# A channel-attention stage in fp32: pooled terms added by VectorE, main output terms ahead of the attention weights, tail taps divided anew

## The chip, the cores and the metric

The kernel runs on the 8 cores of one Trainium2 chip. Each core computes one of 8 images (192 channels, 32x32 pixels) with the same program and its own copy of the weights; the cores exchange nothing. The metric is the time of one execution in microseconds of device time, that of the slowest core.

## What is computed

Two layers stand behind one another, each added to its input. The first is a Swin window-attention block with an MLP. The second, which the change touches, is a channel attention with convolutions (the reference, cut to what matters here):

```python
xn  = layernorm_over_channels(groupnorm(x))
qkv = dwconv3x3(einsum("bchw,oc->bohw", xn, w_qkv))
q, k, v = split(qkv)                       # 8 heads of 24 channels, N = 1024 pixels
qn, kn  = q / norm(q), k / norm(k)         # over the pixels
attn = relu(einsum("bhcn,bhdn->bhcd", qn, kn) * temperature)
LP = relu(resize(pool(v_chunk, s)))        # s = 1, 3, 5, 7 for four chunks of 48 channels
HP = concat(dwconv3x3(v[:72]), dwconv5x5(v[72:144]), dwconv7x7(v[144:]))    # each with a bias
out = 24 ** -0.5 * einsum("bhcd,bhdn->bhcn", attn, v) + qn * HP + LP
x = x + einsum("bchw,oc->bohw", out, w_proj)
```

## The kernel before

**Names.** Channels 0 to 127 ("main") lie on the partitions with 1024 pixels in a row; the 64 others ("tail") lie folded, both halves of the image on 128 partitions with 512 pixels. `hf` is a half of the image (16 rows). PE is TensorE, DVE VectorE, ACT ScalarE, POOL GpSimd, SP the engine that issues the DMAs. Every engine has its instructions in a fixed order, written out by hand, and waits on semaphores. `Banks` assigns the 8 PSUM banks to uses in a fixed rotation: `claim` waits until the bank's previous use was read, `filled`/`wait_full` and `freed`/`wait_taken` tell of a full and of a read bank.

**The stage.** From about 125 us on the second layer's convolutions and its attention run together:

- The 3x3 convolution of q and k (18 taps each) is on VectorE, that of k's and q's tails (`KQ`) on ScalarE (products) and POOL (additions, L575), that of v on TensorE with diagonal weights (`cv`).
- The tail of HP is a convolution with 49 taps, divided over three engines. `V_TAPS` = 22 taps are on VectorE: `tail_tap`, L1507 to 1527, alternating between two sums in PSUM, each `SCALAR_TENSOR_TENSOR` reading `vtp` in SBUF and the sum in PSUM. `N_G` = 13 are made as products by ScalarE (`product`, L1207) in a ring of four buffers and added by POOL into `hpt[2]` (L585, each addition waiting for the one before). The 14 others, `T_TAPS`, are on TensorE (`tail_taps`, L838, bank use `tt`), 4 small matmuls a tap. After POOL's fifth addition it raises the squared norms to the power -1/2 (`inv`).
- The main part of HP: inner taps on TensorE (`inner_taps`, `P_INNER`: 2 before the edge taps, 3 within the q/k products) into the banks `hp`, four on VectorE (`inner_tap`, L1544 to 1561), and eight edge taps of channels 64 to 127 on TensorE from a copy made by DMA (`edge_taps`), which ScalarE turns into `eb`. VectorE's second inner tap, L1559, adds `eb`.
- Pooling: `pool_values` transposes v and multiplies with the pooling matrix; VectorE makes `pooled` from it (L1580 to 1585). `spread_pooled` and `spread_tail` multiply with `up_m`; ScalarE's Relu of that is `lpr0` (main) and `lpr1` (tail), which lie in the tile `hn`.
- `gram`, L868, transposes k and q in 8 blocks (bank uses `qkt`), ScalarE copies each (`tok`, in the page `qk_tokens`), and TensorE forms the channel-by-channel products. From these VectorE makes the attention weights `a0`, `a1` (`attention_weights`, L1564 to 1577). `weigh_projection` multiplies them with the output projection on TensorE, and ScalarE scales the result into `gtu`, `gt_tail` and `tail_w` (in the page `gt_main`, `gt_tail`, `tail_weights`).

**The end.** `outputs`, L918, has four groups of products that sum up in the same three banks `y`: pooled terms (`wps` with `lpr0`), weighed values (`gtu` with v), main terms (`wps` with `hpd` = qn * HP), and tail terms (`tail_w` with `tails`, in which VectorE has added `lpr1`). Each group is two matmuls of 128x512 and two of 64x512. A matmul in fp32 stands as two records in the trace. Then VectorE adds x (L1628, L1631) and SP stores.

**What sets the order on VectorE.** `POOL_AT` = 10 tail taps, then `pooled`; taps up to `SQUARES_AT` = 14, then the wait for ScalarE's three sums of squares (L1588); the other taps; the inner taps; the attention weights, which wait for `gram`; then for each half `hpd` = bank `hp` + `hpd` (L1609) and `hpd` = hpd * inv * q (L1611); then the tail: + `hpt[2]` (L1615), * invq * q (L1619), + `lpr1` (L1624).

**What sets it on ScalarE.** Squares of q, k, kq with products 0 and 1 between them, products 2 to 5, the edge sums, products 6 and 7, then for each block of `gram` a copy and a product, q's tail and the inverse norms, and only then the three Relus and the scalings.

Of the kernel before, what the change touches and what calls it, by code (L numbers as in the profile page):

```python
# [26 lines left out]
HT = N // 2  # L27
# [18 lines left out]
V_TAPS, N_G = 22, 13  # L46
# [161 lines left out]
def swin_and_channel_attention(nc, x, first_in, wqkv_in_d, w1_in_d, wl_in_d, late_in, wp1_in, pool_in, up_in, chmask_in, y):  # L208
    ctx = ExitStack()
    with ctx:  # L210
# [185 lines left out]
        taps_i, hp_ready = sem("hp_taps"), sem("hp_sums_ready")  # L396
# [51 lines left out]
        SQUARES_AT, POOL_AT, WEIGHTS_AFTER = 14, 10, 3  # L448
# [143 lines left out]
        def _(pe):  # L592
# [226 lines left out]
            def inner_taps(hp, taps, stop=False):  # L819
# [7 lines left out]
                return last  # L827
# [40 lines left out]
            def gram(hp):  # L868
# [5 lines left out]
                for b in range(9):  # L874
# [7 lines left out]
                    if b in GRAM_INNER:  # L882
                        k = INNER_FIRST + GRAM_INNER.index(b)
                        last = inner_taps(hp, (k,))
                        if k == len(P_INNER) - 1:
                            last.then_inc(hp_ready, 1)
# [31 lines left out]
            def outputs():  # L918


                y0, yt = [ps.claim(pe, ("y", hf)) for hf in HALVES], ps.bank(("y", "tail"))

                def add(weight, src, ready, start=False, stop=False):
                    for hf in HALVES:
                        pe.wait_ge(*ready(hf))
                        last = mm(y0[hf][:, :], weight(hf)[:, 0:C0], src(hf), start=start, stop=stop)
                        if stop:
                            last.then_inc(ps.filled(("y", hf)), 1)

                def add_tail(weight, src, start=False, stop=False):  # L930
                    for hf in HALVES:
                        last = mm(yt[64 * hf:64 * hf + 64, :], weight(hf), src(hf), start=start, stop=stop)
                    return last

                def inside(parts, hf):
                    return parts[:, 2 + HR * hf:2 + HR * hf + HR, 2:2 + W]

                tail_terms = lambda hf: tail_w[:, hf, :], lambda hf: tails[:, hf, :]
                terms = lambda hf: wps[:, 0, :], lambda hf: hpd[:, HR * hf:HR * hf + HR, :]
                pooled_terms = lambda hf: wps[:, 0, :], lambda hf: lpr0[:, HT * hf:HT * hf + HT]  # L940
                ready = lambda hf: (ps.freed(("lp", 0, hf)), ps.place[("lp", 0, hf)][1] + 1)
                add(*pooled_terms, ready, start=True)
                ps.claim(pe, ("y", "tail"))
                add_tail(lambda hf: wps[:, 0, C0:C], pooled_terms[1], start=True)
                pe.wait_ge(gt_ready, 4)
                add(lambda hf: gtu[:, :], lambda hf: inside(vv, hf), lambda hf: (gt_ready, 4))
                add_tail(lambda hf: gt_tail[:, :], lambda hf: inside(vv, hf))
                add(*terms, lambda hf: (crpe_ready, 1 + hf))
                add_tail(lambda hf: wps[:, 0, C0:C], terms[1])
                pe.wait_ge(s_tailw, 2)  # L950
                add(*tail_terms, lambda hf: (crpe_ready, 3 + hf), stop=True)
                add_tail(lambda hf: tail_w[:, hf, C0:C], tail_terms[1], stop=True).then_inc(ps.filled(("y", "tail")), 1)
# [796 lines left out]
```

## Time and profile before

| | us |
|---|---|
| median of 3 runs | 192.39 (191.52 to 193.02) |
| the profiled execution | 193.32 |
| its span, first to last instruction of the slowest core, 3 | 190.2 (all cores: 188.2 to 190.2) |
| TensorE busy | 172.0 (91%) |
| VectorE busy | 139.1 (73%) |
| ScalarE busy | 101.9 (54%) |
| GpSimd (POOL) busy | 78.3 (41%) |

The span is that of one core; the time of an execution is some 3 us longer than it. All times of the trace below are counted from the first instruction of the core. The duration of an operation in the trace contains what it waits for once it is with its engine; the idle time ahead of it, in brackets, is what its engine waited before that, with the releaser.

### The profile page before, as it was taken

To read this page: it belongs to the slowest core of one execution; us is meant where nothing else is said; L and a number is where in the kernel's file an instruction comes from. 1 tells how busy PE (TensorE), PEld (TensorE's weight loads), DVE (VectorE), ACT (ScalarE), POOL (GpSimd) and SP (SyncE) were. 2 spreads that over 40 slices of the span, in tenths; PEclk is the share of its full clock that TensorE was granted. 3 is DMA by queue.
4 is the path that set the end of the run, shared out by engine and by line. 5 is a ranking of instruction groups with operands and counts; after the bars stand their busy time and mean duration, and the time that the engine had idled before them with its cause. 6 is when DMAs were issued, how large, how long until landed. Compare 5 with 4: busy or idle time off the path is not lost.

```text
span 189.9 us, 3842 instructions; the slowest of 8 cores (188.2 to 190.2 us)
## 1 busy us (share of the span) xinstructions
PE 172.0 (91%) x1454; PEld 126.2 (66%) x1454; DVE 139.1 (73%) x327; ACT 101.9 (54%) x212; POOL 78.3 (41%) x144
## 2 busy tenths in 40 slices
PE   0199899999999999999999789999999998999991
PEld 0198797789789988887898578874367333664220
DVE  0537956399988899697854838999999699939123
ACT  0086464527974968151003463679996977785000
POOL 8010599940803030006102700007997989970000
PEclk9999966999999999999999999999999999999998
DMA  4999100000000000000000000020219400000005
GB/s 135 287 319 306 45 5 0 5 0 3 3 0 3 0 3 0 0 2 0 0 3 0 0 0 0 3 66 3 59 40 203 98 3 2 0 0 0 0 0 166
DMA packets 2627, 8.38 MB, mean 44 GB/s; under 512 B 393, under 2 KB 542, under 8 KB 2610
## 3 DMA queue, kind: packets, MB, share of 16 engines
q1 hardware_dynamic: 2610, 8.15, 15.6%
q8 instruction: 11, 0.18, 0.4%
q14 instruction: 6, 0.05, 0.1%
HBM read 5.17 MB, written 0.79 MB: 31 GB/s over the span
## 4 chain that ended last, share of the span: by engine, by line
PE 78%; ACT 7%; DVE 7%; DMA 3%; issue 1%; POOL 1%; DVEq 0%; ACTq 0%
PE bank L594 70%; DMA X<-in_x 3%; PE bank L671 2%; PE bank L737 2%; DVE gst_n L1279 1%; DVE bst L1314 1%; PE bank L880 1%; ACT v_tokens L1018 1%; ACT nrm L1015 1%; PE bank L657 1%; DVE nc_tail L1341 1%; ACT hp L1207 1%; DVE image L1504 1%; DVE nc_lower L1341 1%; ACT q_tail L1018 1%
## 5 line engine op out<-in xcount | busy, mean ns | idle before, releaser
L594 PE MATMUL bank<-first_constants 128*128 128x128 f32 x108 | 15.3, 297 | 8.6 <-DMA first_constants<-in_first 8.6
L594 PEld LDWEIGHTS bank<-first_constants 128*128 128x128 f32 x108 | 13.9, 207 | 8.7 <-DMA first_constants<-in_first 8.6
L524 POOL TENSOR_TENSOR rs<-ve,neg_half 128x2 f32<-128x2 f32 x12 | 8.5, 705 | 25.5 <-DVE ve L1308 25.1
L575 POOL TENSOR_TENSOR image<-image,h 128x512 f32<-128x512 f32 x8 | 10.0, 1270 | 21.2 <-ACT h L1175 21.2
L1526 DVE SCALAR_TENSOR_TENSOR bank<-vt_padded,first_constants,bank 128x512 f32<-128x512 f32 x19 | 12.8, 744 | 0.0
L1097 ACT ACTIVATE hid<-bank,bias 128x512 f32<-128x512 f32 x12 | 8.1, 684 | 8.3 <-PE bank L594 8.1
L1504 DVE SCALAR_TENSOR_TENSOR image<-raw,first_constants,image 128x512 f32<-128x512 f32 x16 | 10.9, 745 | 0.1
L1015 ACT ACTIVATE h<-X,gnb,grs 128x512 f32<-128x512 f32 x2 | 1.5, 806 | 15.9 <-POOL gnb L517 15.9
L575 POOL TENSOR_TENSOR image<-image,hp 128x512 f32<-128x512 f32 x8 | 10.0, 1272 | 0.0
L585 POOL TENSOR_TENSOR hp_tail<-hp_tail,h 128x512 f32<-128x512 f32 x7 | 9.1, 1299 | 0.7
L594 PE MATMUL bank<-both,w1s 128*128 128x512 f32 x24 | 9.3, 390 | 0.0
L1504 DVE SCALAR_TENSOR_TENSOR bank<-raw,first_constants,bank 128x512 f32<-128x512 f32 x14 | 9.3, 751 | 0.0
L515 POOL TENSOR_TENSOR grs<-gve,neg_half 128x2 f32<-128x2 f32 x2 | 1.4, 707 | 18.0 <-DVE gve L1299 18.0
L1421 DVE TENSOR_TENSOR hid_lower<-hid,hid_upper 128x512 fp32r<-128x512 f32 x12 | 8.3, 693 | 0.4
L585 POOL TENSOR_TENSOR hp_tail<-hp_tail,hp 128x512 f32<-128x512 f32 x6 | 7.9, 1317 | 0.9 <-ACT hp L1207 0.2
L594 PE MATMUL bank<-raw_v,diag_v 64*64 64x512 f32 x36 | 7.9, 588 | 0.0
L594 PE MATMUL bank<-raw_v_swapped,diag_v 64*64 64x512 f32 x36 | 7.9, 588 | 0.0
L1385 DVE TENSOR_REDUCE mx<-bank 128x8 f32<-128x512 f32 x8 | 5.5, 685 | 3.3 <-PE bank L594 3.3
L594 PE MATMUL bank<-nc_tail,wls 128*128 128x512 f32 x20 | 7.8, 391 | 0.0
L594 PE MATMUL bank<-up,w1s 128*128 128x512 f32 x24 | 7.5, 395 | 0.0
L1279 DVE BATCH_NORM_STATS2 gst_n<-X 128x6 f32<-128x512 f32 (+1 forms) x4 | 2.5, 676 | 6.7 <-DMA X<-in_x 6.7
L594 PE MATMUL bank<-nc_upper,wls 128*128 128x512 f32 x20 | 6.4, 402 | 0.9 <-DVE nc_tail L1341 0.9
(278 smaller groups left out, 532.8 us busy)
## 6 DMA issues: line engine op xcount, KB each, us to landing
late_constants<-in_late SPq DMA_DIRECT2D x1, 996.0 KB
w_in<-in_w SPq DMA_DIRECT2D x1, 768.0 KB, 10.2
wqkv_in<-in_wqkv SPq DMA_DIRECT2D x1, 704.0 KB, 7.8
wl_in<-in_wl SPq DMA_DIRECT2D x1, 640.0 KB, 14.1
v_edges<-v_padded SPq DMA_DIRECT2D x2, 315.0 KB, 5.3
v_edges<-v_padded SPq DMA_DIRECT2D x2, 288.0 KB, 3.7
X<-in_x SPq DMA_DIRECT2D x1, 512.0 KB, 5.9
out_y<-X SPq DMA_DIRECT2D x2, 256.0 KB, 2.1
```

The costliest lines, as they stand in the source:

```text
L524: chain.done(gp.tensor_tensor(rs[:, h, own], ve[:, h, own], neg_half[:, own], ALU.pow))
L575: gp.tensor_tensor(dst, dst, image(products[n % RING]), ALU.add).then_inc(taps_kq, 1)
L585: gp.tensor_tensor(acc, acc, products[n % RING], ALU.add).then_inc(products_added, 1)
L594: return pe.matmul(dst, lhsT, rhs, start=start, stop=stop, skip_group_check=True)
L671: last = pe.transpose(both[kt][0:n, 128 * blk:128 * blk + 128], src[:, hf, blk, cols], ident)
L737: last = pe.transpose(bank[:, cols], sp[:, h, r, cols], ident)
L1097: act.activation(hid[:, n % GELU_RING, :], ps.wait_full(act, step)[:, :], ACT.Gelu, bias=bias[:, 4 + m:5 + m]).then_inc(ps.freed(step), 1)
L1279: chain.done(dve.bn_stats(gst_n[0:n, k, j, :], src[:, HT * j:HT * j + HT]))
L1385: chain.done(dve.tensor_reduce(mx[:, h, r, :], bank, AX_X, ALU.max))
L1421: dve.tensor_tensor(hidl[:, h, m, :], own, hidu[:, h, m, :].bitcast(F32), ALU.subtract).then_inc(hidl_ready, 1)
L1504: op = dve.scalar_tensor_tensor(dst, pix, vec[:, col:col + 1], acc, ALU.mult, ALU.add)
L1526: op = dve.scalar_tensor_tensor(dst, pix, w, acc, ALU.mult, ALU.add)
```

## The change

1. `V_TAPS` 22 becomes 25, `N_G` 13 becomes 14, so TensorE keeps 10 of the 49 tail taps instead of 14. `POOL_AT` becomes 12 and `SQUARES_AT` 15.
2. `spread_pooled` moves ahead of the edge taps and `spread_tail` ahead of `gram`; ScalarE's Relus move with them: those of `lpr0` ahead of the last square, that of `lpr1` behind the edge sums. The rotation of the banks 1 and 5 follows.
3. VectorE adds `lpr0` to `hpd` itself, and the group of pooled terms goes.
4. The main terms come first among the output products, with the banks 6 and 7, ahead of `weigh_projection`; the weighed values come last. On VectorE `attention_weights` comes behind both halves of `hpd`.

```diff
-V_TAPS, N_G = 22, 13
+V_TAPS, N_G = 25, 14
...
-        ps.add((1, 5), [("vt", j) for j in range(4)] + [("qkt", b) for b in range(8)] + [("lp", 0, 0), ("lp", 0, 1), ("lp", 1)])
+        ps.add((1, 5), [("vt", j) for j in range(4)] + [("lp", 0, 0), ("lp", 0, 1), ("lp", 1)] + [("qkt", b) for b in range(8)])
...
-        ps.add((4, 5, 1), [("y", 0), ("y", 1), ("y", "tail")])
+        ps.add((6, 7, 5), [("y", 0), ("y", 1), ("y", "tail")])
...
-        SQUARES_AT, POOL_AT, WEIGHTS_AFTER = 14, 10, 3
+        SQUARES_AT, POOL_AT = 15, 12
...
             inner_taps(hp, range(INNER_FIRST))
+            spread_pooled()
             sums = ps.claim(pe, ("edges",))
             pe.wait_ge(edges_copied, 64)
             edge_taps(hp, sums)
+            spread_tail()
             gram(hp)
-            spread_pooled()
-            spread_tail()
+            y0 = [ps.claim(pe, ("y", hf)) for hf in HALVES]
+            add(*terms, lambda hf: (crpe_ready, 1 + hf), start=True)
             weigh_projection()
-            outputs()
+            yt = ps.claim(pe, ("y", "tail"))
+            add_tail(lambda hf: wps[:, 0, C0:C], terms[1], start=True)
+            pe.wait_ge(s_tailw, 2)
+            pe.wait_ge(gt_ready, 4)
+            add(*tail_terms, lambda hf: (crpe_ready, 3 + hf))
+            add_tail(lambda hf: tail_w[:, hf, C0:C], tail_terms[1])
+            add(lambda hf: gtu[:, :], lambda hf: inside(vv, hf), stop=True)
+            add_tail(lambda hf: gt_tail[:, :], lambda hf: inside(vv, hf), stop=True).then_inc(ps.filled(("y", "tail")), 1)
...
             products_to(2)
+            for hf in HALVES:
+                use = ("lp", 0, hf)
+                act.activation(lpr0[:, HT * hf:HT * hf + HT], ps.wait_full(act, use)[:, :], ACT.Relu).then_inc(ps.freed(use), 1)
             square(2, KQ, taps_kq, 16)
...
-                if k == WEIGHTS_AFTER:
-                    attention_weights()
...
-                dve.scalar_tensor_tensor(hpd[:, rows, :], hpd[:, rows, :], inv[:, 0:1], img[Q0][:, rows, :], ALU.mult, ALU.mult).then_inc(crpe_ready, 1)
+                if hf == 0:
+                    dve.wait_ge(inv_ready, 1)
+                chain.done(dve.scalar_tensor_tensor(hpd[:, rows, :], hpd[:, rows, :], inv[:, 0:1], img[Q0][:, rows, :], ALU.mult, ALU.mult))
+                ps.wait_taken(dve, ("lp", 0, hf))
+                chain.wait()
+                dve.tensor_tensor(hpd[:, rows, :], hpd[:, rows, :], image(lpr0[:, HT * hf:HT * hf + HT]), ALU.add).then_inc(crpe_ready, 1)
+            attention_weights()
```

**How the instructions move.** In the following, L numbers of after are those of the changed kernel, in which the same code stands 5 to 12 lines from where it was. TensorE, from the last block of `gram` on (`qk_tokens`: q/k products; `up_m`: spreading; `late_constants,a`: the weighed projection), before:

```order
L594 MATMUL bank<-qk_tokens 128x72
L594 MATMUL bank<-up_m,pooled 128x512 x2
L594 MATMUL bank<-up_m,pooled 64x512 x2
L594 MATMUL bank<-late_constants,a 128x192 x2
L594 MATMUL bank<-late_constants,a 64x192 x4
L594 MATMUL bank<-hn,late_constants 128x512 x2
L594 MATMUL bank<-hn,late_constants 64x512 x2
L594 MATMUL bank<-v_padded,gt_main 128x512 x2
L594 MATMUL bank<-v_padded,gt_tail 64x512 x2
L594 MATMUL bank<-hp_vector,late_constants 128x512 x2
L594 MATMUL bank<-hp_vector,late_constants 64x512 x2
L594 MATMUL bank<-tails,tail_weights 128x512 x2
```

and after:

```order
L594 MATMUL bank<-qk_tokens 128x72
L594 MATMUL bank<-hp_vector,late_constants 128x512 x2
L594 MATMUL bank<-late_constants,a 128x192 x2
L594 MATMUL bank<-late_constants,a 64x192 x4
L594 MATMUL bank<-hp_vector,late_constants 64x512 x2
L594 MATMUL bank<-tails,tail_weights 128x512 x2
L594 MATMUL bank<-tails,tail_weights 64x512 x2
L594 MATMUL bank<-v_padded,gt_main 128x512 x2
L594 MATMUL bank<-v_padded,gt_tail 64x512 x2
```

The pooled group (`hn,late_constants`) is gone, and the main terms (`hp_vector`) stand on both sides of the weighed projection. VectorE, from the last inner taps on (`hp_vector` is `hpd`, `hn` holds `lpr0` and `lpr1`), before:

```order
L1561 SCALAR_TENSOR_TENSOR hp_vector<-v_padded,first_constants,bank 128x512 x2
L1567 TENSOR_SCALAR rq<-inv,first_constants 128x1
L1568 TENSOR_SCALAR rq<-inv,first_constants 128x1
L1572 SCALAR_TENSOR_TENSOR a<-bank,rq,late_constants 128x144
L1573 SCALAR_TENSOR_TENSOR a<-bank,rq,late_constants 64x72
L1575 TENSOR_SCALAR a<-a 128x144
L1577 TENSOR_SCALAR a<-a 64x72
L1609 TENSOR_TENSOR hp_vector<-bank,hp_vector 128x512
L1611 SCALAR_TENSOR_TENSOR hp_vector<-hp_vector,inv,image 128x512
```

and after:

```order
L1552 SCALAR_TENSOR_TENSOR hp_vector<-v_padded,first_constants,bank 128x512 x2
L1597 TENSOR_TENSOR hp_vector<-bank,hp_vector 128x512
L1601 SCALAR_TENSOR_TENSOR hp_vector<-hp_vector,inv,image 128x512
L1604 TENSOR_TENSOR hp_vector<-hp_vector,hn 128x512
L1597 TENSOR_TENSOR hp_vector<-bank,hp_vector 128x512
L1601 SCALAR_TENSOR_TENSOR hp_vector<-hp_vector,inv,image 128x512
L1604 TENSOR_TENSOR hp_vector<-hp_vector,hn 128x512
L1558 TENSOR_SCALAR rq<-inv,first_constants 128x1
L1559 TENSOR_SCALAR rq<-inv,first_constants 128x1
L1563 SCALAR_TENSOR_TENSOR a<-bank,rq,late_constants 128x144
```

The six operations on `hpd`, two of them new, stand ahead of the attention weights. ScalarE, between product 1 and the copies for `gram`, after (`image` to `raw`: a square; `vt_padded`: products; `hn`: the Relus):

```order
L1198 ACTIVATE h<-vt_padded,first_constants 128x512
L1229 ACTIVATE hn<-bank 128x512 x2
L1112 ACTIVATE raw,ssq<-image 128x32x32
L1198 ACTIVATE hp<-vt_padded,first_constants 128x512 x2
L1198 ACTIVATE h<-vt_padded,first_constants 128x512 x2
L1006 ACTIVATE edge_sums<-bank,first_constants 64x512
L1233 ACTIVATE hn<-bank 128x512
```

Before, neither `hn` row stood there; both followed the inverse norms behind `gram`.

## Rows read from the trace of the kernel before

**Rows 1.** Chain of waits: start us, us, what

```profile
171.55 14.51 PE bank L594 x48
```

**Rows 2.** Timeline of TensorE, 137 to 186: start, us, engine line op, out<-in, shapes

```profile
137.83 0.38 PE L594 MATMUL bank<-vt_padded,diag_tail 64*64 64x256 f32 x1
...
144.08 0.33 PE L859 MATMUL bank<-first_constants,hp_vector 128*128 128x128 f32 x1
...
151.00 7.15 PE L594 MATMUL bank<-v_edges,diag_edges 128*64 128x512 f32 x32
158.09 0.55 PE L880 MATMUL bank<-first_constants,image 128*128 128x128 f32 x3
...
164.88 0.60 PE L594 MATMUL bank<-v_swapped,diag_inner 64*64 64x512 f32 x2
...
169.24 1.93 PE L594 MATMUL bank<-up_m,pooled 84*128 84x512 f32 x4
...
172.56 1.73 PE L594 MATMUL bank<-late_constants,a 128*128 128x192 f32 x12
174.21 2.99 PE L594 MATMUL bank<-hn,late_constants 128*128 128x512 f32 x8
...
183.04 2.99 PE L594 MATMUL bank<-tails,tail_weights 128*128 128x512 f32 x8
```

**Rows 3.** Timeline of VectorE, 149 to 177

```profile
149.18 0.35 DVE L1580 COPY pooled<-bank 84x192 f32<-84x192 f32 x1 [2.66 <-PE bank L594]
...
150.03 1.08 DVE L1585 TENSOR_TENSOR pooled<-pooled,chmask 84x192 f32<-84x192 f32 x1
...
153.74 4.69 DVE L1526 SCALAR_TENSOR_TENSOR bank<-vt_padded,first_constants,bank 128x512 f32<-128x512 f32 x7
...
160.64 1.42 DVE L1559 SCALAR_TENSOR_TENSOR bank<-v_padded,first_constants,edge_sums 128x512 f32<-128x512 f32 x1
...
165.91 0.20 DVE L1567 TENSOR_SCALAR rq<-inv,first_constants 128x1 f32<-128x1 f32 x1
...
169.44 0.37 DVE L1572 SCALAR_TENSOR_TENSOR a<-bank,rq,late_constants 128x144 f32<-128x144 f32 x1 [3.20 <-PE bank L594]
...
171.39 0.75 DVE L1611 SCALAR_TENSOR_TENSOR hp_vector<-hp_vector,inv,image 128x512 f32<-128x512 f32 x1
...
173.45 0.69 DVE L1615 TENSOR_TENSOR hp_tail<-hp_tail 128x512 f32<-128x512 f32 x1
...
175.12 1.40 DVE L1624 TENSOR_TENSOR tails<-hp_tail,hn 64x512 f32<-64x512 f32 x2
```

**Rows 4.** Timeline of GpSimd (POOL), three of its additions

```profile
149.62 1.28 POOL L575 TENSOR_TENSOR image<-image,hp 128x512 f32<-128x512 f32 x1
...
160.22 1.27 POOL L585 TENSOR_TENSOR hp_tail<-hp_tail,hp 128x512 f32<-128x512 f32 x1
...
161.64 1.54 POOL L585 TENSOR_TENSOR hp_tail<-hp_tail,hp 128x512 f32<-128x512 f32 x1
```

**Rows 5.** Source line L585: durations ns min/median/max, first and last start

```profile
L585 POOL TENSOR_TENSOR hp_tail<-hp_tail,h x7: 1276/1279/1398, 150.9 to 169.0; 128x512 f32<-128x512 f32 x7
```

**Rows 6.** Timeline of ScalarE, 152 to 176

```profile
152.00 1.08 ACT L1121 ACTIVATE raw<-image 128x1024 f32<-128x1024 f32 x1
...
158.20 0.68 ACT L1015 ACTIVATE edge_sums<-bank,first_constants 64x512 f32<-64x512 f32 x1 [2.55 <-PE bank L594]
...
170.90 1.08 ACT L1255 ACTIVATE hn<-bank 128x512 f32<-128x512 f32 x2
...
174.40 0.86 ACT L1015 ACTIVATE tail_weights<-bank,rk_tail 64x192 f32<-64x192 f32 x2 [1.13 <-PE bank L594]
...
175.55 0.31 ACT L1015 ACTIVATE gt_tail<-bank,inv 128x64 f32<-128x64 f32 x1
```

**Rows 7.** Windows of core 7: busy us of each engine, granted clock, DMA

```profile
96.00:103.00 7.00, 7.00 (x36) 7.00 (x36) 1.72 (x6) 1.52 (x2) 1.27 (x6) 0.51 0.00 0
...
107.00:120.00 13.00, 11.14 (x68) 9.35 (x69) 8.73 (x23) 6.99 (x17) 2.41 (x8) 1.00 0.00 0
```

More of the change, by code:

```diff
@@ L826, in inner_taps @@
                             last = mm(hp[hf][out:out + C1, :], dn[own, hf, k, :], src[own, dy:dy + HR, dx:dx + W], start=(k == 0), stop=False)
-                return last
+                        if k == len(P_INNER) - 1:
+                            last.then_inc(ps.filled(("hp", hf)), 1)
             def edge_taps(hp, sums):
@@ L883, in gram @@
                         k = INNER_FIRST + GRAM_INNER.index(b)
[L884 to L886 removed]
+                        inner_taps(hp, (k,))
                     if b >= 1:
@@ L916, in spread_tail, with add @@
                 last.then_inc(ps.filled(("lp", 1)), 1)
[L918 to L924, printed above, removed]
+            def add(weight, src, ready=None, start=False, stop=False):
+                for hf in HALVES:
+                    if ready:
                         pe.wait_ge(*ready(hf))
[L926 to L952, printed above, removed]
@@ new lines, in add, with add_tail, inside @@
+                    last = mm(y0[hf][:, :], weight(hf)[:, 0:C0], src(hf), start=start, stop=stop)
+                    if stop:
+                        last.then_inc(ps.filled(("y", hf)), 1)
+            def add_tail(weight, src, start=False, stop=False):
+                for hf in HALVES:
+                    last = mm(yt[64 * hf:64 * hf + 64, :], weight(hf), src(hf), start=start, stop=stop)
+                return last
+            def inside(parts, hf):
+                return parts[:, 2 + HR * hf:2 + HR * hf + HR, 2:2 + W]
@@ L1235, in _ @@
             products_to(2)
+            for hf in HALVES:
+                use = ("lp", 0, hf)
+                act.activation(lpr0[:, HT * hf:HT * hf + HT], ps.wait_full(act, use)[:, :], ACT.Relu).then_inc(ps.freed(use), 1)
             square(2, KQ, taps_kq, 16)
@@ L1238, in _ @@
             affine(eb[C1:C0, :, :], image(ps.wait_full(act, ("edges",))[0:C1, :]), 1.0, vec[C1:C0, V_HB:V_HB + 1]).then_inc(ps.freed(("edges",)), 1)
+            act.activation(lpr1[:, :], ps.wait_full(act, ("lp", 1))[:, :], ACT.Relu).then_inc(ps.freed(("lp", 1)), 1)
             products_to(8)
@@ L1252, in _ @@
                 copy(rk2[own, :], inv[0:64, 2:3]).then_inc(shift_ready, 1)
-            for hf in HALVES:
-                use = ("lp", 0, hf)
-                act.activation(lpr0[:, HT * hf:HT * hf + HT], ps.wait_full(act, use)[:, :], ACT.Relu).then_inc(ps.freed(use), 1)
-            act.activation(lpr1[:, :], ps.wait_full(act, ("lp", 1))[:, :], ACT.Relu).then_inc(ps.freed(("lp", 1)), 1)
             act.wait_ge(shift_ready, 4)
@@ L1605, in _ @@
                 use = ("hp", hf)
-                bank = ps.bank(use)
-                dve.wait_ge(hp_ready, 1)
+                bank = ps.wait_full(dve, use)
                 dve.wait_ge(taps_i, 2 * NV_INNER)
```

4 lines of the change are left out of this document (3 added, 1 removed).

## The prediction

> **What bounds the kernel now.** I read the chain of waits first, from its end. Its last long piece is TensorE without a stop, 14.51 us from 171.55, and then one VectorE addition and the store [rows 1]. So at the end TensorE's own row of products sets the time, and what is taken out of it there is worth its full length, as long as its operands are in time. Then I read TensorE's timeline backwards from 186.0: tail terms at 183.04, ahead of them the main attention terms and the weighed values, the pooled terms at 174.21, the weighed projection at 172.56, the pooled spreading at 169.24, the q/k products from 158.09, the edge taps at 151.00, the transposes for pooling at 144.08, the tail taps at 137.83 [rows 2]. Between 137.8 and 169 it waits little. VectorE waits 2.66 us for the pooled products at 149.18 and 3.20 us for the q/k products at 169.44, and nowhere else before the end [rows 3]. So it has some 5 us of slack, and the change spends it. POOL is adding products at 149.62 [rows 4] and goes on to 170.27: 13 additions of the tail's products, the first at 150.9 and the last at 169.0 [rows 5]. ScalarE waits at several places [rows 6].
>
> **What one row says about two engines.** VectorE's L1559 takes 1.42 us, while operations of its size take 0.74 to 0.75 (L1611) [rows 3]. It is the only 512-wide one in that stretch that reads two tensors in SBUF (v_padded and edge_sums); the taps read one and a PSUM bank. POOL's addition of that moment ends at 161.49, and L1559's last 0.75 us begin at 161.3. The next POOL addition takes 1.54 instead of 1.28 us [rows 4]. L1585 (pooled times chmask, both in SBUF, 84x192) takes 1.08 us, three times as long as the neighbouring copy of its size with 0.35, and ends 0.2 us behind the POOL addition of 149.62 [rows 3, 4]. So here a VectorE operation with two SBUF inputs waits until about 0.17 us before the end of POOL's addition, and the next POOL addition waits for it. The change adds two such operations (hpd + lpr0, both in SBUF) and moves two others, L1611, to a time at which POOL is still adding. In the kernel before, both L1611 stand at 171.39 and later, behind POOL's last addition [rows 3, 5].
>
> **The change, part by part** (times of the profiled core; "earlier" and "later" against its own rows).
>
> 1. Four tail taps fewer on TensorE. 14 taps take 144.08 - 137.83 = 6.25 us [rows 2], of which 0.2 is the end of the last one: 0.43 a tap, 4 x 0.43 = 1.73 us. The transposes begin at 142.35, the pooled products end at 147.4, POOL's and ScalarE's next steps come as much earlier. The four diagonals that POOL no longer builds are early work beside a busy TensorE: nothing.
> 2. Three taps more on VectorE at 0.66 us (153.74, 7 in 4.69 us with the last one's tail [rows 3]). Two are put ahead of the pooled step: 12 taps end at 147.8, and the copy waits no more. The multiplication L1585 asks at 148.6, is let in as POOL's addition ends (149.62 + 1.28 - 1.73 = 149.17), and `pooled` is there at 149.4.
> 3. Spreading moved ahead of the edge taps. TensorE ends its inner taps at 151.00 - 1.73 = 149.27 and begins spreading at 149.5. The pair costs 1.93 us (169.24 [rows 2]), so the edge taps begin at 151.4, 0.4 later than before. Their copies had landed by 151.00, as no wait stands ahead of that row. Then 7.15 us and the tail's spreading, 172.56 - 171.55 = 1.0 us [rows 1, 2]: the q/k products begin at 159.5 (1.4 later), end their inner taps at 166.8, and end at 170.6 (169.24 - 0.1 + 1.4).
> 4. ScalarE. Between product 1 and the last square (152.00 - 1.73 = 150.3) stand now the two Relus (1.08 us for two, 170.90 [rows 6]), the second waiting for the second spreading at 151.4. The square runs from 152.0, product 2 at 153.05 (the row before has it at 153.04). VectorE, which asks for the squares after 15 taps at 151.3, waits until 153.2: 1.9 us. That wait is the slack of the pooled copy, moved. Product 6 comes behind the edge sums (158.20 + 0.4) and the third Relu at 160.9, so POOL's seventh addition begins 0.7 later than 160.22.
> 5. VectorE behind the wait. Ten taps are left from 153.3 where eight were left from 153.74: 1.31 - 0.44 = 0.9 later. L1559 waits for POOL again, and the inner taps end at 165.91 + 0.75 = 166.7. Six operations follow. With 0.69 each (171.39 to 173.45 is three) they would take 4.2 us, 166.8 to 171.0. With POOL adding they don't. POOL's additions depend on one another, start to start 1.42 us (160.22, 161.64), so the eleventh to fourteenth run from about 166.9 on. The first L1611 asks at 167.5 and gets in at 168.0 (0.5 waited); the addition behind it finds POOL's next in front and waits 0.9; the second L1611 0.3; the last addition 0.9. Sum 2.6 to 2.7: the second half is ready at 173.8, POOL's last addition ends at 173.3.
> 6. The attention weights come behind that. The q/k products, ready at 170.6, no longer hold them up: the two scalings 0.35, then 1.2 us as from 169.44: a_ready at 175.3. The new group of main attention terms fills 2 us of the time ahead, the rest TensorE stands idle: 0.5 before its first half, 1.8 before its second, 0.5 before the weights.
> 7. Weighed projection 174.21 - 172.56 = 1.65, to 177.0, then two tail products of the main terms 1.0, to 178.0. ScalarE's four scalings, begun 1.84 behind the start of the projection, end at 177.2 + 1.46 = 178.7 (174.40 to 175.86 [rows 6]). The pooled terms of 174.21 hid them before; with those gone, 0.7 us shows. VectorE's tail chain, 3.1 us from 173.45 to 176.52 [rows 3], goes from 175.3 to 178.4 and is just in time.
> 8. The pooled group (2.99, row 174.21) is gone. Two groups stand behind the wait: 178.75 + 2 x 2.99 less their overlap of 0.07 = 184.7, against 186.03.
>
> Sum against the row of TensorE: -1.73 (taps), -2.99 (pooled group), -0.38 (the wait ahead of the tail's spreading, which had the Relus in front), and +0.25 (waiting for `pooled`), +2.8 (idle before weights), +0.7 (scalings): -1.35. The profiled execution took 193.32 us (span 190.2 and 3.1 around it) and would be 192.0. The runs' median is 192.39, 0.93 less, so the forecast is 192.39 - 1.35 = 191.0.
>
> **Bounds of the unknown.** What the four new meetings of VectorE with POOL cost is not in the trace as a series. Below it is nothing (the 0.75 of L1611 alone). Above it is 1.3 for each, a whole addition, 5.1 us. I take the order of grants as rows 3 and 4 show them once each, because both single meetings fit it to 0.05 us: 2.65.
>
> **A rule against the change.** L1559 got in 0.17 us before POOL's record ended. The Trainium skill, SBUF — State Buffer, section "Who interferes with whom", says that a VectorE instruction with two SBUF inputs contends with a GpSimd one that reads SBUF, and that the first has the shared pair for its whole instruction. By the rule, with whole records, each of the four waits would be about 0.17 longer and the time 191.7; by the row it is 191.0.
>
> **The rivals.**
> - *No meeting that counts* (0.10). If the new additions are not held, VectorE is ready at 171.0, the weights at 172.6, TensorE stands idle less than 0.2 us there, and the two last groups begin at 176.05: 4.1 us earlier, 188.3. For it: the projection and the products would close up. Against it: L1559 and L1585, on a like pair of operands.
> - *One meeting fewer* (0.15). POOL's last addition begins at 172.0, the last VectorE addition asks at 172.2. If POOL is a step ahead (product 6 sooner, or a shorter record), that wait of 0.9 is gone: 190.1.
> - *One more, or whole records* (0.15): +0.9: 191.9. POOL then ends later too, and the tail chain, which waits for all 14 additions, has 0.4 us of room only.
> - *The clock falls* (0.10), the case on the slow side. TensorE would be idle some 3.5 us between 170.6 and 178.8, in four pieces. On core 7 the granted clock was 0.51 from 96 to 103, after which it was 1.00 again [rows 7]: 1.2 instead of 2.4 GHz, with 128x2 products and fillers as the work there. If the same seven microseconds fell on 175.4 to 182.4, 3.4 us of work would be lost, less 0.3 for the idle piece in it: 192.39 - 1.35 + 3.1 = 194.1. It makes the change slower than before from 1.35 us of full-speed work under the half clock on, and by over 1% from 3.3 us on. Against it, in part: core 7 was busy for 11.14 of the 13 us from 107 to 120 and held 1.00; 170.6 to 178.8 would be thinner, with 4.7 of 8.2 us.
> - *The walk as above* (0.50): 190.0 to 192.0, 191.0 in the middle.
>
> **How the numbers follow.** A measurement of this kernel tells a difference of about 1% (1.9 us) from none: the bound is 190.5. A third of the walk's half lies under it (0.17), all of the first rival (0.10), two thirds of the second (0.10): faster 0.37. Slower by over 1% is over 194.3: half of the clock's case, 0.05. The rest, 0.58, is within 1%. The range leaves out most of the first rival's lower half and the clock's case: 188.4 to 193.0.
>
> **What would show it.** In the changed kernel's trace: the transposes for pooling 1.7 us earlier; a VectorE wait of about 1.9 us ahead of the scaling of the squares; the two hpd + lpr0 additions with 1.5 us or so each instead of 0.69, and the first L1611-like one over 1.0; TensorE idle 1.5 to 2 us ahead of the second half of its main terms; 0.7 us ahead of the tail terms for ScalarE. It is wrong if these additions take 0.69 us, or if TensorE waits for the tail chain rather than the scalings.

## The result and the profile after

The changed kernel took 195.28 us (median of 4 executions, 192.99 to 195.64), the kernel before 192.08 beside it (191.52 to 193.02): the ratio is 1.014, 95% interval 1.009 to 1.020. It is slower by 1.4%, and 191.0 with its range was wrong. Timed once more (e11_again, 10 executions) it took 193.65 us (192.83 to 195.35), ratio 1.007 (1.004 to 1.011). Both figures are right: as shown below, its executions are of two kinds, and the two sets hold them in different shares. Where a set holds an execution with one die slower than the other, or one more than 1.5% above its fastest (one in e1, four in e2, one in e3, two in e10, three of the kernel before), its median counts it and its ratio leaves it out.

The profiled execution took 195.36 us. The first thing to read is the list of cores, span and mean granted clock:

```profile
core 0: 190.9 us, clock 0.982
core 1: 191.1 us, clock 0.973
core 2: 189.3 us, clock 0.985
core 3: 193.4 us, clock 0.963
core 4: 191.4 us, clock 0.973
core 5: 189.8 us, clock 0.985
core 6: 189.5 us, clock 0.985
core 7: 189.7 us, clock 0.985
```

Four cores are at 189.3 to 189.8, within the 188.2 to 190.2 of the kernel before. Core 3 is 3.6 to 4.1 us longer than these four, at the lowest clock, and the time is that of the slowest core. TensorE's timeline on core 3 (start, us, the operation, and in brackets the idle time ahead with its releaser):

```profile
150.90 3.00 PE L594 MATMUL bank<-up_m,pooled 84*128 84x512 f32 x4 [1.68 <-DVE pooled L1576]
153.83 9.45 PE L594 MATMUL bank<-v_edges,diag_edges 128*64 128x512 f32 x32
163.11 1.03 PE L594 MATMUL bank<-up_m,pooled 84*64 84x512 f32 x4
...
178.21 1.12 PE L594 MATMUL bank<-hp_vector,late_constants 128*128 128x512 f32 x2 [1.60 <-DVE hp_vector L1604]
```

and the same engine on core 6, which is undisturbed:

```profile
150.06 1.98 PE L594 MATMUL bank<-up_m,pooled 84*128 84x512 f32 x4 [1.66 <-DVE pooled L1576]
151.97 7.16 PE L594 MATMUL bank<-v_edges,diag_edges 128*64 128x512 f32 x32
158.95 1.04 PE L594 MATMUL bank<-up_m,pooled 84*64 84x512 f32 x4
...
171.62 1.10 PE L594 MATMUL bank<-hp_vector,late_constants 128*128 128x512 f32 x2 [0.46 <-DVE hp_vector L1597]
174.32 1.12 PE L594 MATMUL bank<-hp_vector,late_constants 128*128 128x512 f32 x2 [1.61 <-DVE hp_vector L1604]
175.98 1.70 PE L594 MATMUL bank<-late_constants,a 128*128 128x192 f32 x12 [0.54 <-DVE a L1568]
...
179.35 2.96 PE L594 MATMUL bank<-tails,tail_weights 128*128 128x512 f32 x8 [0.81 <-ACT gt_tail L1006]
...
184.20 1.10 PE L594 MATMUL bank<-v_padded,gt_tail 128*64 128x512 f32 x4
```

Two things are to be seen. On both cores TensorE stands idle twice where it had not before: 1.66 to 1.68 us ahead of the spreading, where 0.25 was forecast, and 1.6 us ahead of the second half of the main terms, where 1.8 was forecast. And behind the first gap the same work takes 3.00 + 9.45 us on core 3 and 1.98 + 7.16 on core 6: 3.3 us for nothing but the clock, as the windows of core 3 show (busy us of PE, PEld, DVE, ACT, POOL, then the granted clock, DMA):

```profile
151.70:158.50 6.80, 6.80 (x15) 1.82 (x15) 4.03 (x8) 4.70 (x8) 2.44 (x3) 0.50 0.00 0
158.60:190.00 31.40, 26.97 (x142) 12.27 (x138) 22.70 (x35) 13.36 (x29) 14.66 (x12) 1.00 0.03 11
```

In the first of these stretches TensorE is busy without a stop, at 1.2 instead of 2.4 GHz. What it did ahead of the fall is wait for `pooled`. On core 4 the fall comes at the second gap instead (window of that core, same columns; on core 6 the same stretch has 1.00):

```profile
174.10:177.40 3.30, 2.67 (x5) 1.54 (x6) 2.91 (x9) 0.00 (x0) 0.03 (x1) 0.50 0.00 0
```

Cores 0, 1 and 4 fell there, and have 190.9, 191.1 and 191.4 us. From the start of the second half to the end of the last product they take 11.60, 12.46 and 12.46 us, the five others 10.98. So three cores lost 0.6 to 1.5 us at the second gap, one lost 3.3 at the first, and four nothing.

The cause of the first gap is in the rows of VectorE and POOL on core 6. VectorE:

```profile
147.50 0.34 DVE L1571 COPY pooled<-bank 84x192 f32<-84x192 f32 x1
...
148.32 1.68 DVE L1576 TENSOR_TENSOR pooled<-pooled,chmask 84x192 f32<-84x192 f32 x1
...
168.08 1.16 DVE L1601 SCALAR_TENSOR_TENSOR hp_vector<-hp_vector,inv,image 128x512 f32<-128x512 f32 x1
169.34 1.58 DVE L1604 TENSOR_TENSOR hp_vector<-hp_vector,hn 128x512 f32<-128x512 f32 x1
...
171.55 1.05 DVE L1601 SCALAR_TENSOR_TENSOR hp_vector<-hp_vector,inv,image 128x512 f32<-128x512 f32 x1
172.70 1.56 DVE L1604 TENSOR_TENSOR hp_vector<-hp_vector,hn 128x512 f32<-128x512 f32 x1
```

POOL (two additions that end at 148.56, and the first of the tail, which starts right behind them):

```profile
146.06 2.50 POOL L575 TENSOR_TENSOR image<-image,hp 128x512 f32<-128x512 f32 x2
148.53 1.26 POOL L585 TENSOR_TENSOR hp_tail<-hp_tail,h 128x512 f32<-128x512 f32 x1
```

The multiplication by `chmask` (L1576, 84x192, two SBUF inputs) opened at 148.32, 0.24 us ahead of the end of POOL's addition. POOL's next one, which doesn't depend on the one before it, went first, and the multiplication ended 0.21 behind that: 1.68 us, against 1.08 for the same operation in [rows 3], where it opened 0.87 ahead of the end of the addition of 149.62 [rows 4] and went first. That POOL went first is read from these times. In the two profiles of the changed kernel the multiplication took 1.66 to 1.71 us on all sixteen cores.

**Two kinds of executions.** In the two profiles of the changed kernel, a core that fell behind the first gap has a mean clock of 0.963 and a span of 192.3 us or more. Of the 14 executions of the changed kernel seven have such a core (mean clock 0.963 or 0.964), and took 194.20 to 195.64 us; the other seven took 192.83 to 193.84. The first set had three of four, the second four of ten. In executions that were not profiled the place of the fall is inferred from that clock and span, and a fall on a core that is ahead of the others can stay unseen: in e2 below, core 0 fell there with a mean clock of 0.977 and a span of 188.3.

### The profile page after: what moved, and what is told of

It reads as the page before. It is cut to its first block, busy times and chain, and to the rows that moved or that the text cites. A ratio compares the mean times of both kernels' runs of the same rounds, so it can differ in the third digit from the quotient of the medians.

```text
span 193.4 us, 3768 instructions; the slowest of 8 cores (189.3 to 193.4 us)
## 1 busy us (share of the span) xinstructions
PE 171.2 (89%) x1414; PEld 125.1 (65%) x1414; DVE 145.0 (75%) x332; ACT 102.5 (53%) x213; POOL 78.9 (41%) x141
## 4 chain that ended last, share of the span: by engine, by line
PE 60%; DVE 25%; ACT 4%; issue 4%; DMA 4%; POOL 1%; DVEq 0%; SPq 0%; ACTq 0%
PE bank L594 53%; DVE image L1495 5%; DVE bank L1495 5%; DMA X<-in_x 4%; DVE bank L1517 3%; PE bank L671 2%; PE bank L737 2%; DVE bst L1305 1%; DVE hp_vector L1601 1%; DVE pooled L1576 1%; ACT nrm L1006 1%; DVE hp_vector L1604 1%; PE bank L657 1%; DVE bank L1493 1%; DVE hp_vector L1597 1%
## 5 line engine op out<-in xcount | busy, mean ns | idle before, releaser
L1517 DVE SCALAR_TENSOR_TENSOR bank<-vt_padded,first_constants,bank 128x512 f32<-128x512 f32 x22 | 14.8, 746 | 0.0
L585 POOL TENSOR_TENSOR hp_tail<-hp_tail,hp 128x512 f32<-128x512 f32 x6 | 7.9, 1317 | 8.0 <-ACT hp L1198 7.4
L585 POOL TENSOR_TENSOR hp_tail<-hp_tail,h 128x512 f32<-128x512 f32 x8 | 10.7, 1339 | 0.9
L594 PE MATMUL bank<-v_edges,diag_edges 128*64 128x512 f32 x32 | 9.4, 756 | 0.0
```

The lines of the kernel that those rows point to most:

```text
L585: gp.tensor_tensor(acc, acc, products[n % RING], ALU.add).then_inc(products_added, 1)
L594: return pe.matmul(dst, lhsT, rhs, start=start, stop=stop, skip_group_check=True)
L1517: op = dve.scalar_tensor_tensor(dst, pix, w, acc, ALU.mult, ALU.add)
```

## The experiments

The theories: **C**, the clock (idle TensorE at the two gaps lets it fall, on cores that differ from run to run, and the slowest core pays); **P**, the port (VectorE's two-SBUF-input operations meeting POOL make the gaps); and the rival to both, **O**, that the new order is itself longer. The kernel before took 192.12 us (27 executions) beside e1 to e4, 192.48 (24) beside e5 to e8, 192.51 (29) beside e9 to e12. Each ratio is to these, with its 95% interval.

### e1_fillers: TensorE kept busy in both gaps

```diff
+def keep(bank, n):
+    for _ in range(n):
+        mm(bank[:, 0:128], ident, ident)
...
+keep(ps.claim(pe, ("lp", 0, 0)), 6)     # in spread_pooled
 ps.wait_taken(pe, ("pool",))
...
+keep(ps.claim(pe, ("gt",)), 6)          # in add, ahead of half 1
...
+keep(bank, 2)                           # in weigh_projection
 pe.wait_ge(a_ready, 3)
```

> The changed kernel with 14 filler matmuls (128x128 against the identity, 0.22 to 0.24 us each) in TensorE's gaps: 6 ahead of the pooled spreading, 6 ahead of the second half of the main terms, 2 ahead of the weighed projection. Nothing else changes; the fillers' results are overwritten. Theory C (the gaps let the granted clock fall on single cores, and the slowest core sets the time): no core shows a clock under 1 between 145 and 186, all spans lie at 189.3 to 190.3, and the time is 191.5 to 192.5, 1.5% under the changed kernel. Rival P alone (only the waits at the shared port count) and rival S (VectorE's three more taps are too much for it): the fillers do nothing or cost 0.2, the time stays at 195.

192.26 us, ratio 1.000 (0.998 to 1.003), no clock fall in the stage on any core. TensorE on core 7:

```profile
149.35 1.60 PE L594 MATMUL bank<-first_constants 128*128 128x128 f32 x12
151.11 1.98 PE L594 MATMUL bank<-up_m,pooled 84*128 84x512 f32 x4
153.02 7.15 PE L594 MATMUL bank<-v_edges,diag_edges 128*64 128x512 f32 x32
...
173.62 1.50 PE L594 MATMUL bank<-first_constants 128*128 128x128 f32 x12
175.40 1.13 PE L594 MATMUL bank<-hp_vector,late_constants 128*128 128x512 f32 x2 [0.28 <-DVE hp_vector L1612]
```

The waits are as long as before, only filled. Products whose results nobody reads, added to a kernel, took its ratio from 1.014 (1.007 in e11) to 1.000. What is left, 192.26 instead of 191.0, is not the clock's.

### e2_psum: `hpd` kept in PSUM until its last step

```diff
-dve.tensor_tensor(hpd[:, rows, :], image(bank[:, :]), hpd[:, rows, :], ALU.add)
+acc = image(ps.bank(("sums", hf))[:, :])
+dve.tensor_tensor(acc, image(bank[:, :]), hpd[:, rows, :], ALU.add)
...
-dve.scalar_tensor_tensor(hpd[:, rows, :], hpd[:, rows, :], inv[:, 0:1], img[Q0][:, rows, :], ALU.mult, ALU.mult)
+dve.scalar_tensor_tensor(acc, acc, inv[:, 0:1], img[Q0][:, rows, :], ALU.mult, ALU.mult)
...
-dve.tensor_tensor(hpd[:, rows, :], hpd[:, rows, :], image(lpr0[:, HT * hf:HT * hf + HT]), ALU.add)
+dve.tensor_tensor(hpd[:, rows, :], acc, image(lpr0[:, HT * hf:HT * hf + HT]), ALU.add)
```

> The changed kernel, with the two steps between bank hp and hpd kept in the PSUM banks of the inner taps, so that each of the six operations on hpd reads one tensor in SBUF and one in PSUM. Theory P (two SBUF inputs wait for POOL's addition): all six take 0.68 to 0.76 us instead of 1.0 to 1.6, the second half is ready 2.7 us sooner, TensorE's 1.6 us ahead of it shrink under 0.3, cores with an even clock span 186.5 to 187.5 instead of 189.5, and the time is 189.5 to 192.5 (one core may still fall at the gap ahead of the spreading). Rival: if the long durations are not the second SBUF input but a busy memory in general, the six stay above 1.0 us and the time moves by less than 0.5 us.

192.21 us, as the 192.12 of the kernel before; without the four longest of its eleven executions the ratio is 0.996 (0.991 to 1.000). VectorE on core 6, first half:

```profile
167.21 0.76 DVE L1602 SCALAR_TENSOR_TENSOR bank<-bank,inv,image 128x512 f32<-128x512 f32 x1
168.07 0.69 DVE L1605 TENSOR_TENSOR hp_vector<-bank,hn 128x512 f32<-128x512 f32 x1
```

With one operand in PSUM the same values take 0.76 and 0.69 instead of 1.16 and 1.58, and the four meetings of `hpd` are gone with POOL still adding. The second gap is gone (the main terms run as one, 2.03 us) and no core falls there. The first gap is not: cores 0 and 7 fell behind it and have 188.3 and 190.4 us, the others 185.3 to 187.3. Of the eleven executions, eight have a core at 0.959 or 0.960, as core 7 here, and took 191.98 to 193.15 us; the three others took 189.95, 190.07 and 191.19. P holds for the second gap, C for what is left.

### e3_later: the pooled spreading behind the edge taps

```diff
 inner_taps(hp, range(INNER_FIRST))
-spread_pooled()
...
 edge_taps(hp, sums)
+spread_pooled()
 spread_tail()
```

(The Relus of `lpr0` move behind the edge sums.)

> The changed kernel with the pooled spreading behind the edge taps instead of ahead of them, and its Relus behind the edge sums. Theory: TensorE's wait of 1.7 us for pooled goes, and VectorE's wait of 2.8 us for the squares too; POOL's idle 4.2 us ahead of its third addition shrinks to 0.2; the q/k products begin 1.6 us sooner, cores with an even clock span 187.5 to 188.3. The four meetings with POOL and TensorE's gap of 1.6 us ahead of the second half stay, so single cores may still fall: time 190 to 193.5. Rival S (VectorE has too many taps): the q/k side comes earlier but VectorE's inner taps do not end more than 0.5 us earlier, and the even cores stay above 189.

192.44 us, ratio 1.000 (0.998 to 1.002). The first gap is gone and no core falls near 150, and all eight fall at the second. On core 1, the slowest:

```profile
175.03 2.07 PE L594 MATMUL bank<-hp_vector,late_constants 128*128 128x512 f32 x2 [1.60 <-DVE hp_vector L1604]
176.90 2.29 PE L594 MATMUL bank<-late_constants,a 128*128 128x192 f32 x12
```

Of the two, 2.07 stands for 1.12 us and 2.29 for 1.70. The wait of 0.54 ahead of the weights is hidden in that: from the start of the second half to the last product it is 11.78 us against 10.98 at full clock, 0.8 more, and 0.7 to 1.4 on the eight cores.

### e4_both: e2 and e3 together

> Both edits together: spreading behind the edge taps, and hpd's steps in PSUM. If the waits at the port and the early spreading are the whole loss, the two gains add: the second half of hpd is ready 4.3 us sooner than in the changed kernel, even cores span 185 to 186, no gap of TensorE over 0.8 us, and the time is 187.5 to 189, under the kernel before by 1.5 to 2.3%. Rival S: VectorE becomes the bound at the hpd step and the time stays above 190.5.

188.83 us, ratio 0.982 (0.978 to 0.986): faster than both kernels. Spans 184.9 to 186.8, no fall up to the last product, and no filler in it. The operations on `hpd` take 0.69 to 0.76, and TensorE on core 7 reads

```profile
149.67 7.16 PE L594 MATMUL bank<-v_edges,diag_edges 128*64 128x512 f32 x32 [0.56 <-DMA v_edges<-v_padded]
156.76 2.99 PE L594 MATMUL bank<-up_m,pooled 84*128 84x512 f32 x8
170.76 2.03 PE L594 MATMUL bank<-hp_vector,late_constants 128*128 128x512 f32 x4
```

Here the work that the change takes out comes back as time. O falls: the order of the output products is the changed kernel's.

### e5_old_split and e6_split_alone: the two halves of the change

e5 is the changed kernel with the old division of the tail taps, e6 the kernel before with the new one.

```diff
-V_TAPS, N_G = 25, 14
+V_TAPS, N_G = 22, 13
...
-SQUARES_AT, POOL_AT = 15, 12
+SQUARES_AT, POOL_AT = 14, 10
```

> The changed kernel with the division of the taps as before (22 on VectorE, 13 products, 14 on TensorE; pooled after 10 taps, squares after 14): the new order alone. With port and clock as causes: pooled comes about when TensorE ends its inner taps, so the gap ahead of the spreading is under 0.5 us and no core falls there; the six operations on hpd still meet POOL two or three times (one addition fewer), and a gap of 1 to 1.6 us ahead of the second half stays, at which some cores fall: time 191.5 to 194.5. Rival S (the new division is what costs): 192 or less with all six operations hardly changed.

> The kernel before with the new division of the taps (25, 14, 10, pooled after 12 taps, squares after 15) and its old order. By the walk TensorE comes out 1.7 us sooner, VectorE has taps in place of its wait for pooled, and the pooled terms still cover the scalings: no gap of TensorE over 0.8 us, no core's clock falls after 140, time 190.2 to 191.0. Rival S: VectorE's hpd step comes too late and the time is 192 or more.

Both 191.00 us, ratios 0.992 (0.989 to 0.995) and 0.991 (0.988 to 0.994). e6 came at the upper end of what I had expected. e5 came out faster, within the time of its rival, that the new division is what costs. e6 speaks against that rival, as the division alone gains, and the trace of e5 says why it is faster. VectorE and TensorE on core 6:

```profile
148.41 1.08 DVE L1576 TENSOR_TENSOR pooled<-pooled,chmask 84x192 f32<-84x192 f32 x1
...
171.92 0.69 DVE L1604 TENSOR_TENSOR hp_vector<-hp_vector,hn 128x512 f32<-128x512 f32 x1
```

```profile
149.55 1.98 PE L594 MATMUL bank<-up_m,pooled 84*128 84x512 f32 x4
...
172.66 1.13 PE L594 MATMUL bank<-hp_vector,late_constants 128*128 128x512 f32 x2 [0.73 <-DVE hp_vector L1604]
```

VectorE is early here and waits 2.01 us for TensorE's pooled products, as in the kernel before, and POOL has waited 1.37 us for ScalarE. The multiplication opens 0.87 us ahead of the end of POOL's addition (149.28) and goes first: 1.08. TensorE, with four taps more, comes later. So `pooled` is there first. At the end POOL has 13 additions instead of 14 and is through (171.26), so the last meeting of the walk does not happen, and the second gap is 0.73. No core fell. Each half gains 0.8 to 0.9%, together they lose 0.7 to 1.4%: the loss is an interaction. With the new division the multiplication comes too late for POOL's addition (1.67 to 1.73 us on seven of the eight cores of e6 as well) and TensorE comes earlier. That costs nothing as long as TensorE does the spreading 18 us later (167.95 on core 6 of e6, where the multiplication ends at 150.38); the new order puts the two next to each other.

### e7_pooled and e8_all: the multiplication's product read from PSUM

```diff
-dve.tensor_tensor(pooled[:, 0:C0], bank[0:NPOOL, C + C1:2 * C], pooled[:, 0:C0], ALU.add)
+dve.tensor_tensor(both[0:NPOOL, 0:C0], both[0:NPOOL, C + C1:2 * C], pooled[:, 0:C0], ALU.add)
...
-dve.tensor_tensor(pooled[:, :], pooled[:, :], chmask[:, :], ALU.mult)
+dve.tensor_tensor(pooled[:, :], both[0:NPOOL, 0:C], chmask[:, :], ALU.mult)
```

e7 is the changed kernel with this alone, e8 is e4 with it.

> The changed kernel, with the two additions ahead of the multiplication by chmask writing to the PSUM bank they read from, so that this multiplication reads one tensor in SBUF and one in PSUM. If the 1.7 us of that 84x192 multiplication are a wait at the port: it takes 0.35 to 0.45 us, TensorE's gap ahead of the spreading falls from 1.7 to 0.4 us, VectorE's wait for the squares from 1.8 on an even core to 0.5 to 0.8, no core falls near 150; the hpd step and the gap of 1.6 us ahead of its second half stay and many cores may fall there, as in the kernel with the later spreading: even cores about 188.3, time 191.5 to 194. Rival: the multiplication is slow of itself (84 partitions, SBUF result) and stays over 1 us.

> The kernel with both edits (later spreading, hpd's steps in PSUM) and the multiplication by chmask read from PSUM as well. The spreading is no longer waited for, so the multiplication is off TensorE's path; it frees VectorE by 1.3 us, which then waits for the squares or the hp banks. Expected: the same as with both edits within 0.5%, 188.3 to 189.2. If VectorE bounds that kernel's end (its hpd step followed its inner taps without a wait), it gains up to 0.7 us: 188.0.

e7: 191.77 us, ratio 0.997 (0.994 to 1.000). The multiplication takes 0.35 instead of 1.68 us, and the first gap is 0.33 to 0.38 on all cores, with no fall behind it. TensorE on core 6:

```profile
148.46 1.98 PE L594 MATMUL bank<-up_m,pooled 84*128 84x512 f32 x4 [0.34 <-DVE pooled L1577]
...
174.41 3.11 PE L594 MATMUL bank<-late_constants,a 128*128 128x192 f32 x12 [0.54 <-DVE a L1568]
```

Seven cores fell at the second gap (on core 6 3.11 for 1.70 us), only core 4 did not: 186.7 us against 187.2 to 189.3. e8: 189.14 us, ratio 0.980 (0.976 to 0.985), as e4: where the spreading comes behind the edge taps, nobody waits for `pooled`.

### e9_first, e10_second, e11_again, e12_pooled_fill: one gap at a time

e9 has e1's fillers at the first gap alone, e10 at the second (with the two ahead of the weights). e12 is e7 with e10's fillers.

> The changed kernel with six 128x128 filler products ahead of the wait for pooled, and none at the second gap. Theory (the clock falls after either gap, on whichever cores the gap catches; the fall after the first gap is the dear one, 2.3 us of edge taps and 1.0 of spreading): no core shows a half clock near 150, most show one at 171 to 178, which costs 1 to 2.6 us on a core; time 193.3 to 194.8. Rival (only the first gap matters): 192.0 to 192.6, as with both gaps filled (192.26).

> The changed kernel with six fillers ahead of the second half of the main attention terms and two ahead of the weights, none ahead of the spreading. Theory (the first gap catches one or two cores of eight, and the slowest core sets the time): one or two cores show a half clock at 149 to 158 and are 3 us longer, none falls at 171 to 178; time 194.3 to 195.6, about the changed kernel's own. Rival (the first gap alone seldom matters): 192.0 to 192.8.

> The changed kernel unaltered, timed on the chip of the three others so that they have their own yardstick: 194.8 to 195.7, with one core longer than the others by 2 us or more in most executions. If it were 193 or less, the loss of the first runs was a matter of the chip.

> The changed kernel with the pooled multiplication reading its product from PSUM (as in e7) and fillers at the second gap and ahead of the weights (as in e10). Theory (e7's 191.77 still holds a fall of the clock at 171 to 178 on seven of eight cores, worth 0.5 to 2.6 us each beside the undisturbed core's 186.7): no core falls there, spans 186 to 188, time 189.5 to 190.8. Rival (the falls of e7 lie on cores with slack): 191.5 to 192.0, as e7.

- e9: 193.03 us (192.39 to 193.52), ratio 1.002 (1.000 to 1.004). No fall at 150, five cores fell behind the second gap in the profile. It came a little under the expectation, and above the rival's.
- e10: 192.82 us (191.64 to 195.19), ratio 1.001 (0.997 to 1.004) without the two longest. Against my expectation the median is at the upper end of the rival's range. But the executions are of two kinds: three with a core at 0.963 (194.03, 194.99, 195.19), seven without (191.64 to 193.40). The profiled one, 194.99, has two such cores. TensorE on one of them:

```profile
149.85 3.00 PE L594 MATMUL bank<-up_m,pooled 84*128 84x512 f32 x4 [1.67 <-DVE pooled L1583]
152.78 9.45 PE L594 MATMUL bank<-v_edges,diag_edges 128*64 128x512 f32 x32
```

  On the other six the same gap of 1.67 to 1.69 left the clock at 1.00. So the first gap costs 3.3 us where it strikes, and strikes the slowest core in three of ten executions here and in seven of 14 of the changed kernel; I had put it at nearly all of them.
- e11: 193.65 us, below the 194.8 to 195.7 that I expected, for the same reason.
- e12: 190.53 us (190.17 to 191.42), ratio 0.990 (0.987 to 0.994), no fall in the stage, as the theory had it. Beside e7 the falls at the second gap were worth some 0.7% of the time, beside e1 the gap ahead of the spreading 1.0%.

## Why the prediction was wrong

**The step that failed first is the wait for `pooled`** (parts 2 and 3): forecast 0.25 us, measured 1.68, a term mis-sized by 1.4. Three arrivals make it: that of the multiplication, that of POOL and that of TensorE. I count each from VectorE's first tail tap on core 3, 139.80 in the kernel before and 140.37 in the changed one. The multiplication asked 8.8 us behind that tap, as forecast (148.6; measured 149.16). POOL's addition ended 9.04 behind it and not 9.37 (149.17; measured 149.41). I had moved POOL's row by the 1.73 of the taps, but its whole wait for ScalarE went. In the kernel before, and then in the changed one without a wait (both core 3):

```profile
145.93 2.50 POOL L575 TENSOR_TENSOR image<-image,h 128x512 f32<-128x512 f32 x2 [2.01 <-ACT h L1175]
...
146.88 2.53 POOL L575 TENSOR_TENSOR image<-image,hp 128x512 f32<-128x512 f32 x2
```

So the multiplication was 0.25 ahead of the end and not 0.57, did not get in, and stood behind POOL's next addition. `pooled` came 0.8 us later than forecast. Two of the profile's rows had shown VectorE getting in at the end of an addition, both for operations that had asked 0.8 or more ahead. I took that for the order of grants.

The other 0.6 of the 1.4 is TensorE, which came 8.85 behind the tap and not 9.47 (149.27; measured 149.22). I had overlooked that in the profile before, cores 0 to 3 had a granted clock of 0.81 for some microseconds between 123 and 129, with TensorE busy throughout. That made it late there by 0.64 us: 4.76 us for what takes 4.12 on core 6. TensorE's group and a window of core 3, then the same of core 6 (columns as above):

```profile
125.51 4.76 PE L594 MATMUL bank<-raw_vt_quarters,diag_v 64*64 64x256 f32 x72
126.00:129.00 3.00, 3.00 (x54) 1.91 (x48) 3.00 (x5) 2.95 (x7) 0.00 (x0) 0.81 0.22 56
...
125.91 4.12 PE L594 MATMUL bank<-raw_vt_quarters,diag_v 64*64 64x256 f32 x72
126.00:129.00 3.00, 3.00 (x59) 2.12 (x62) 3.00 (x6) 2.87 (x6) 0.00 (x0) 1.00 0.36 82
```

None of the sixteen cores of the changed kernel has that lag. Against an undisturbed core the change therefore gains nothing: from the first tail tap to the end of the span core 6 takes 49.7 us in the kernel before (140.19 to 189.9) and 50.0 in the changed one (139.54 to 189.5). The whole 1.4 turns 191.0 into 192.4, and e1, in which nothing else is lost, has 192.26; e12, where the wait is mended, has 190.53. Whether the lag is also in the median of 192.39, from which the forecast was counted, no run shows; if it were, 0.8 alone would give 191.8. My rival of one meeting more (191.9) had a price of this kind, 0.9, but placed among the four at the end, where it did not happen.

**The second is the clock rival**, right in the half clock and near in the price (3.1 us; measured 3.3), wrong in its chance of 0.10 and its place. That the price fits is in part luck: I took the seven microseconds from one stretch of another stage, and the falls at the first gap last 6.8 us, while those at the second last from about 3 (core 0) to 7 (core 4). I had placed it behind the waits at the end. It came behind the wait that I had costed at 0.25, ahead of 9 us of unbroken products, and also behind the other gap, where it costs 0.6 to 1.5 us. I weighed it as if one core ran. Eight do, each with its own chance, and the slowest gives the time: of the sixteen cores in the two profiles of the changed kernel three fell at the first gap, and half of all executions had one that did.

**The rest of the walk held.** On core 6 the last product ends at 185.30, 35.24 us from the start of the spreading; the walk had 149.5 to 184.7, 35.2. Step by step, with 0.56 us of later start taken off:
- spreading and edge taps (part 3): 151.97 - 0.56 = 151.4, forecast 151.4;
- VectorE's wait for the squares (part 4): 1.76, forecast 1.9;
- the four meetings (part 5): L1601 1.16 and 1.05, L1604 1.58 and 1.56, over 0.75 and 0.69 each by 2.5, forecast 2.65; the second half ready at 174.26 - 0.56 = 173.7, forecast 173.8 (my own terms, 171.0 + 2.65, add up to 173.65);
- idle TensorE ahead of the first half, the second and the weights (part 6): 0.46, 1.61, 0.54, forecast 0.5, 1.8, 0.5;
- the scalings (part 7): 0.81, forecast 0.7;
- the two last groups (part 8): 179.35 - 0.56 = 178.8, forecast 178.75.

The rule of the Trainium skill (SBUF — State Buffer, section "Who interferes with whom"), that the first has the shared pair for its whole instruction, agrees with L1576 but for an edge: its own 0.35 us began some 0.14 ahead of the end of POOL's record (148.53 + 1.26), and with one operand in PSUM (e7) it waited for none. Who is first can't be read from the opening of a record: L1576 opened at 148.32, the addition that went ahead of it at 148.53. The four waits at the end came out at 2.5 us, by the edge and not by whole records. The rivals with fewer meetings did not happen in the changed kernel. e2 made the first of them true (188.3): with the 1.4 of the wait for `pooled` that is 189.7, and its three executions without a core at 0.959 took 189.95, 190.07 and 191.19. e4 is nearer with 188.83, but it moves the spreading too.

Settled: the gap ahead of the spreading by e3 and e7, the gap ahead of the second half by e2, the clock by e1 and e12, the interaction by e5 and e6. Open: why one core falls behind a gap of 1.68 us and the next one does not behind the same gap; and from how far ahead of the end of POOL's addition VectorE still gets in. Where POOL's next addition doesn't depend on the running one it lies between 0.25 (no) and 0.87 us (yes). Where it does, 0.50 was enough: the second L1601 opened at 171.55, POOL's addition on core 6 was

```profile
170.51 1.54 POOL L585 TENSOR_TENSOR hp_tail<-hp_tail,h 128x512 f32<-128x512 f32 x1
```

and L1601 took 1.05, so it did not stand behind another one.

## What to carry to other kernels

Cost an idle gap of the bounding engine twice: its own length, and the clock behind it, with a chance that grows with the number of cores that can be struck, since the slowest gives the time. Ahead of a long unbroken run of products a gap of 1.7 us is the dearest place: move other products into it, as e3 does, or shorten the step it waits for. Where VectorE and POOL work side by side, keep one of VectorE's two inputs in PSUM: it took three assignments and made a step of 1.58 us one of 0.69. Compare the engines' rows on several cores before walking along those of one: on the profiled core one engine can be late by a lower clock that the others did not have. And two changes that each gain can lose together when they bring a producer and its consumer next to each other; read the room between them again after both.

## What the runs showed of the hardware that I had not expected

- Granted clock: TensorE idle for 1.60 to 1.69 us, with busy stretches on both sides, was followed by 1.2 GHz on some of the cores at one and the same gap. At the second gap on all eight in e3, seven in e7, five in e9, three and four in the two profiles of the changed kernel, and none in e5, where it is 0.73; at the first on one and two in the changed kernel, two in e2 and two in e10.
- Fillers of 1.5 to 1.6 us in such a gap: the clock stayed at 2.4 GHz behind it on all cores of the profiles (first gap e1 and e9, second e1, e10 and e12), and they cost nothing: on core 6 the second half starts at 174.31 with them and at 174.32 without.
- VectorE against POOL: an 84x192 multiplication takes 0.35 us with a PSUM operand, 1.08 when it is let in behind the running addition, and 1.68 when POOL's next addition goes first.
